# A Mamba layer's state reads: four quads on TensorE become two, and the steps of a unit are put in a new order

## What was changed

Only two quads (passes 0, 1 and 8, 9) are still lifted; the 12 other passes are read by GpSimd and totalled by TensorE. GpSimd drives passes 0, 1, 4, 5, 8, 9 and 12 in place of eight others, VectorE the nine that are left. Two additions that TensorE did into PSUM by an identity matrix, followed by a copy on ScalarE, become one `tensor_tensor` each on VectorE: `delta` (twice in a unit) and the residual (once in a unit). The steps of a unit stand at other passes on all engines, and the four transposed blocks of a quad are lifted, copied and multiplied one in each of four passes.

```diff
-    LIFTED = (0, 4, 8, 12)
+    LIFTED = (0, 8)
-    POOL_DRIVES = (2, 3, 6, 7, 10, 11, 14, 15)
-    POOL_PLAN = {0: (3,), 3: (6,), 4: (7,), 7: (10,), 8: (11,), 11: (14,), 13: (15,), 15: (NI + 2,)}
+    POOL_DRIVES = (0, 1, 4, 5, 8, 9, 12)
+    POOL_PLAN = {0: (4,), 1: (5,), 6: (8, 9), 8: (12,), 14: (NI, NI + 1)}
 GpSimd
-                    if k == 12 and u + 1 < NU:
+                    if k == 10 and u + 1 < NU:
                         take_dx(u + 1)
 VectorE
+            def take_delta(u, h):
+                bank = (bank_b, bank_a)[h]
+                dve.wait_ge(dt_ln, DI * u + h + 1)
+                nc.vector.tensor_tensor(delta[:, u % 2, h, :], bank[:], dt_ln1p[:, h, :],
+                                        ALU.add).then_inc(delta_ready, 1)
+            def add_out(u):
+                dve.wait_ge(out_ready, u + 1)
+                nc.vector.tensor_tensor(x_res[:, u, :], bank_b[:], x_res[:, u, :], ALU.add).then_inc(x_ready, 1)
-                    if k == 2 and u > 0:
+                    if k == 4 and u > 0:
                         take_y(u - 1, 1)
-                    if k == 10:
+                    if k == 12:
                         take_y(u, 0)
                     scan(u, k)
-                    if k == 0 and u + 2 < NU:
+                    if k == 3 and u + 2 < NU:
                         front.vector_stats(dve, u + 2)
+                    if k == 6 and nxt:
+                        take_delta(u + 1, 0)
+                    if k == 8 and nxt:
+                        take_delta(u + 1, 1)
+                    if k == 10 and u > 0:
+                        add_out(u - 1)
 TensorE
-                    if k == 8 and nxt:
-                        sum_delta(u + 1, 0)
-                    if k == 10 and nxt:
-                        sum_delta(u + 1, 1)
-                add(bank_b[:], consts["ident"][:], x_res[:, u, :], start=True)
+                    for q, k0 in enumerate(LIFTED):
+                        v, t = divmod(u * NI + k - k0 - 2, NI)
+                        if v >= 0 and t < TU:
+                            lift(v, q, t)
...
 ScalarE
                         for q, k0 in enumerate(LIFTED):
-                            if k == k0 + 2:
-                                copy_lift(u, q, g)
-                            if k == k0 + 3:
-                                copy_lift(u, q, GS + g)
-                    if k == 3 and nxt:
+                            v, t = divmod(u * NI + k - k0 - 3, NI)
+                            if g == 0 and v >= 0 and t < TU:
+                                copy_lift(v, q, t)
+                    if k == 2 and nxt:
                         silu(u + 1)
-                    if k == 5:
+                    if k == 6:
                         copy_dx(u, 1)
-                    if k == 7 and nxt:
+                    if k == 5 and nxt:
                         softplus_dt(u + 1, 0)
-                    if k == 9 and nxt:
+                    if k == 7 and nxt:
                         softplus_dt(u + 1, 1)
-                    if k == 8 and nxt:
-                        copy_delta(u + 1, 0)
-                    if k == 10 and nxt:
-                        copy_delta(u + 1, 1)
-                    if k == 10 and u > 0:
-                        copy_out(u - 1)
-                    if k == 13 and nxt:
+                    if k == 14 and nxt:
                         copy_dx(u + 1, 0)
...
```

More of the change, by code:

```diff
@@ L832, in mamba_layer @@
         (xt_ready, z0_ready, z1_ready, z0_copied, z1_copied, c0_ready, c1_ready, xc_ready, gate_ready,
-         bm_ready, dt0_ready, dt1_ready, dt_abs, dt_relu, dt_exp, dt_ln, delta_summed, delta_ready, dx_ready,
+         bm_ready, dt0_ready, dt1_ready, dt_abs, dt_relu, dt_exp, dt_ln, delta_ready, dx_ready,
          dx_copied, y_taken, y_turned, y_copied, out_ready, x_ready) = (m.sem(n) for n in (
@@ L836, in mamba_layer @@
              "gate_ready", "bm_ready", "dt0_ready", "dt1_ready", "dt_abs", "dt_relu", "dt_exp", "dt_ln",
-             "delta_summed", "delta_ready", "dx_ready", "dx_copied", "y_taken", "y_turned", "y_copied", "out_ready",
+             "delta_ready", "dx_ready", "dx_copied", "y_taken", "y_turned", "y_copied", "out_ready",
              "x_ready"))
@@ L926, in _ @@
             take_dx(0)
-            drive(0, 2)
+            drive(0, 0)
+            drive(0, 1)
             for u in range(NU):
@@ L936, in _ @@
                         mask_b(u)
-                    if k == 5 and u + 2 < NU:
+                    if k == 4 and u + 2 < NU:
                         front.gpsimd_rstd(pool, u + 2)
-                    if k == 12 and u + 1 < NU:
+                    if k == 10 and u + 1 < NU:
                         take_dx(u + 1)
@@ L979, in take_y @@
                 dve.wait_ge(summed, reads_to(u, h * NJ + NJ - 1))
+                dve.wait_ge(multiplied, TU * (NQ * u + NQ // DI * (h + 1)))
                 dve.wait_ge(gate_ready, u + 1)
@@ L982, in take_y @@
                 nc.vector.tensor_tensor(y_gated[:], ps_y[:], z_gate[:, u % NZ, h, :], ALU.mult).then_inc(y_taken, 1)
-            drive(0, 0)
-            drive(0, 1)
+            def add_out(u):
+                dve.wait_ge(out_ready, u + 1)
+                nc.vector.tensor_tensor(x_res[:, u, :], bank_b[:], x_res[:, u, :], ALU.add).then_inc(x_ready, 1)
+            take_delta(0, 0)
+            take_delta(0, 1)
             for u in range(NU):
+                nxt = u + 1 < NU
                 for k in range(NI):
-                    if k == 2 and u > 0:
+                    if k == 4 and u > 0:
                         take_y(u - 1, 1)
-                    if k == 10:
+                    if k == 12:
                         take_y(u, 0)
@@ L993, in _ @@
                         drive(u, k + 2)
-                    if k + 2 - NI in DVE_DRIVES and u + 1 < NU:
+                    if k + 2 - NI in DVE_DRIVES and nxt:
                         drive(u + 1, k + 2 - NI)
                     scan(u, k)
-                    if k == 0 and u + 2 < NU:
+                    if k == 3 and u + 2 < NU:
                         front.vector_stats(dve, u + 2)
+                    if k == 6 and nxt:
[4 more added lines that the diff above has]
+                        add_out(u - 1)
             take_y(NU - 1, 1)
+            add_out(NU - 1)
         @block.tensor
@@ L1045, in dt_matrix @@
                     pe.wait_ge(xc_ready, u + 1)
-                    after(pe, y_copied, DI * (u - 1))
                 else:
@@ L1051, in dt_matrix @@
                 op.then_inc(sem, 1)
[L1053 to L1057, removed]
             def skip_term(u, h):
@@ L1101, in turn_y @@
                     after(pe, x_ready, u)
-                else:
-                    pe.wait_ge(xc_ready, min(u + 3, NU))
+                elif u + 2 < NU:
+                    pe.wait_ge(delta_ready, DI * (u + 2) + 1)
                 for t in range(TU):
@@ L1110, in project_out @@
                 pe.wait_ge(y_copied, DI * (u + 1))
-                pe.wait_ge(delta_ready, min(DI * (u + 2) + 1, DI * NU))
-                add(bank_b[:], consts["ident"][:], x_res[:, u, :], start=True)
                 for j in range(TU):
                     for h in range(DI):
-                        op = add(bank_b[:, j * P:(j + 1) * P], y_t[:, h, j * P:(j + 1) * P], w_out[:, h, :],
-                                 stop=h == DI - 1)
+                        op = mm(bank_b[:, j * P:(j + 1) * P], y_t[:, h, j * P:(j + 1) * P], w_out[:, h, :],
+                                h == 0, h == DI - 1)
                 op.then_inc(out_ready, 1)
@@ L1128, in _ @@
             dt_matrix(0, 1)
-            sum_delta(0, 0)
-            sum_delta(0, 1)
             transpose(1)
@@ L1140, in _ @@
                 for k in range(NI):
-                    if k % NJ == 2:
+                    if k % NJ == 4:
                         skip_term(u, k // NJ)
                     for q, k0 in enumerate(LIFTED):
-                        if k == k0 + 2:
-                            lift(u, q, 0)
-                            lift(u, q, 1)
-                        if k == k0 + 3:
[L1148 to L1154, removed]
-                    if k == 8 and nxt:
-                        sum_delta(u + 1, 0)
-                    if k == 10 and nxt:
-                        sum_delta(u + 1, 1)
+                        v, t = divmod(u * NI + k - k0 - 4, NI)
+                        if v >= 0 and t < TU:
+                            multiply(v, q, t)
                     v, j = (u, k - LAG) if k >= LAG else (u - 1, k + NI - LAG)
@@ L1163, in _ @@
                         conv(u + 1, 1, (2, 3))
-                    if k == 4 and u > 0:
-                        turn_y(u - 1, 1)
[L1166 to L1169, removed]
-                    if k == 7 and nxt:
-                        dt_matrix(u + 1, 1)
+                    if k == 4 and nxt:
+                        b_matrix(u + 1)
+                    if k == 4 and nxt:
+                        dt_matrix(u + 1, 0)
```

(79 more changed lines are left out.)

## The program it belongs to

```python
xc, z = jnp.split(x @ W_in, 2, axis=-1)            # 256 channels each
xc = silu(causal_conv4(xc) + conv_b)
B_ssm = (xc @ W_xproj)[..., D_STATE:]               # 16 states
delta = jax.nn.softplus(xc @ W_dt + b_dt)
deltaA = jnp.exp(delta[..., None] * -jnp.exp(A_log))
dx = delta * xc
def step(s, t):
    s = dA_t * s + dx_t[:, :, None] * B_t[:, None, :]
    y = jnp.einsum('bdn,bn->bd', s, B_t) + Dp * x_t
    return (s, y)
y = ys * jax.nn.silu(z)
x = x + y @ W_out
```

## The kernel as it stood

| | before |
|---|---|
| time, median of 3 runs | 1422.81 us (1422.48 to 1423.54) |
| the profiled execution's own time | 1417.86 us |
| its span | 1416.1 us |
| VectorE busy | 1205.2 us (85%) |
| TensorE matmul busy | 1120.6 us (79%) |
| GpSimd busy | 1012.8 us (72%) |
| ScalarE busy | 949.6 us (67%) |
| granted TensorE clock, mean | 0.932 |

### Profiler output for the unedited kernel

The page is one execution under the profiler, slowest core; times in us unless marked ns, Lnnn a source line. Parts: engine busy times, 40 slices in busy tenths (PEclk is TensorE's granted clock), DMA queues, the critical chain, the costliest instruction groups (busy, mean ns, idle before and its releaser), DMA issues. The chain is left out here.

```text
span 1416.1 us, 22493 instructions
## 1 busy us (share of the span) xinstructions
PE 1120.6 (79%) x7360; PEld 751.3 (53%) x7360; DVE 1205.2 (85%) x1628; ACT 949.6 (67%) x1701; POOL 1012.8 (72%) x771
## 2 busy tenths in 40 slices
PE   5998999597777877778787788878778787776778
PEld 3776766474444545545454454546455454544556
DVE  4999999884588989888888988889898898989788
ACT  3444444484676776877677686867868687685486
POOL 5878878692566767676775867776686677767686
PEclk9999999798889999999999998999999998997989
DMA  4000000000330320303023030311303032130002
GB/s 166 2 0 0 0 0 0 1 2 0 134 136 1 134 114 22 135 1 135 31 105 135 1 135 0 136 63 73 135 1 135 1 135 94 43 135 1 1 23 97
DMA packets 20994, 87.35 MB, mean 62 GB/s; under 512 B 4896, under 2 KB 5664, under 8 KB 12576
## 3 DMA queue, kind: packets, MB, share of 16 engines
q1 hardware_dynamic: 20896, 86.10, 15.4%
HBM read 81.37 MB, written 4.72 MB: 61 GB/s over the span
## 5 line engine op out<-in xcount | busy, mean ns | idle before, releaser
L974 DVE TENSOR_TENSOR_SCAN mamba_states<-mamba_decay,mamba_states 128x512 f32<-128x512 f32 x512 | 587.3, 1209 | 71.6 <-ACT mamba_decay L1284 71.5
L923 POOL TENSOR_TENSOR mamba_states<-mamba_states,mamba_b_all 128x1024 f32<-128x1024 f32 x128 | 305.0, 2383 | 274.2 <-DVE mamba_states L974 257.6
L1284 ACT ACTIVATE mamba_decay<-mamba_delta,mamba_a_neg 128x510 f32<-128x510 f32 x512 | 345.6, 688 | 158.2 <-DVE mamba_states L974 157.8
L962 DVE TENSOR_TENSOR mamba_states<-mamba_ps_dx,mamba_b_all 128x1024 f32<-128x1024 f32 x128 | 260.5, 2036 | 58.4 <-ACT mamba_ps_dx L1265 58.4
L917 POOL TENSOR_TENSOR mamba_states<-mamba_dx,mamba_b_all 128x1024 f32<-128x1024 f32 x128 | 304.0, 2375 | 0.1
L1082 PE MATMUL mamba_ps_st<-ident,mamba_states 128*128 128x128 f32 x1024 | 169.0, 290 | 134.3 <-ACT mamba_lifted_st L1276 121.5
L1082 PEld LDWEIGHTS mamba_ps_st<-ident,mamba_states 128*128 128x128 f32 x1024 | 114.9, 146 | 195.0 <-DVE mamba_states L974 101.2
L1276 ACT COPY mamba_lifted_st<-mamba_ps_st 128x512 f32<-128x512 f32 x256 | 149.1, 582 | 73.9 <-PE mamba_ps_st L1082 73.5
L1007 PE MATMUL mamba_ps_y<-ident,mamba_states 128*128 128x128 f32 x1024 | 157.5, 308 | 4.4 <-POOL mamba_states L923 4.3
L625 PE MATMUL att_ps_sum<-att_kv,att_triangle 128*128 128x288 f32 x512 | 142.0, 410 | 18.1 <-POOL att_kv L495 17.3
L1007 PEld LDWEIGHTS mamba_ps_y<-ident,mamba_states 128*128 128x128 f32 x1024 | 136.6, 161 | 35.3 <-issue 25.5
(11 more groups left out here) (141 smaller groups left out, 1881.8 us busy)
## 6 DMA issues: line engine op xcount, KB each, us to landing
mamba_b_all<-b_rows SPq DMA_DIRECT2D x64, 1024.0 KB, 8.1
mamba_b_diag<-b_rows SPq DMA_DIRECT2D x128, 64.0 KB, 8.3
out_x<-x_res SPq DMA_DIRECT2D x16, 256.0 KB, 2.0
x_res<-in_x SPq DMA_DIRECT2D x1, 3584.0 KB, 13.7
x_res<-in_x SPq DMA_DIRECT2D x1, 512.0 KB, 3.8
conv_w<-in_conv_w SPq DMA_DIRECT2D x1, 512.0 KB, 4.0
b_rows<-mamba_b_t SPq DMA_DIRECT2D x16, 32.0 KB, 1.6
w_in<-in_W_in SPq DMA_DIRECT2D x1, 256.0 KB, 9.2
```

Source lines behind the costliest of these rows:

```text
L923: nc.gpsimd.tensor_tensor(states[:, k % NSC], states[:, k % NSC], b_all[:, u % 2, GS * j:GS * (j + 1), :], ALU.mult).then_inc(read_out, 1)
L962: nc.vector.tensor_tensor(pair(k), ps_dx[:].unsqueeze(1).broadcast_to([P, GS, UC]), b_all[:, u % 2, GS * j:GS * (j + 1), :], ALU.mult).the ...
L974: nc.vector.tensor_tensor_scan(flat, decay[:, n % ND].rearrange("p s t -> p (s t)"), flat, 0.0, ALU.mult, ALU.add).then_inc(scanned, 1)
L1284: nc.scalar.activation(decay[:, n % ND, :, 1:SEQ], seqs(delta[:, u % 2, h, :])[:, :, 1:SEQ], ACT.Exp, scale=a_neg[:, h, GS * j + g:GS * j ...
```

## On the chip

Change in run time: -5.5%.

The changed kernel takes 1344.93 us, the median of 4 runs (1344.02 to 1346.04), against 1422.7 us before: a ratio of 0.9453 (95% interval 0.9436 to 0.9469), 78 us less. The profiled execution has a span of 1343.3 us, 72.8 us less than before.

What follows compares the result with a forecast made beforehand. VectorE was taken to set the pace in the Mamba layer: 61.0 + 4.1 - 6.0 = 59.1 us a unit, 1.9 less, times 16 about 31 us, plus a few for overlapping records: 1387 us, range 1366 to 1413.

Steps and rivals of the forecast that it cites:

- one more drive, 2.04 us: On VectorE in every Mamba unit: a ninth drive adds 2.04 us, all of it on the path.
- about 1.7 of the 7.7 us of VectorE's idle time in a unit: VectorE in a Mamba unit: the new order removes most idle time, keeping about 1.7 of 7.7 us.
- The waits for the copied `dx` and for the gating: VectorE's drives' wait for `ps_dx` should vanish, and the gating's wait too, coming two passes later; no separate size.
- The wait for decays: VectorE's scans waited about twice a unit, up to 3.5 us; the new order was to meet this cause.
- silu fits beside the statistics, a gating and a drive: ScalarE's silu comes while VectorE has these three steps before the next scan needs a decay; no separate size.
- the summed gain of 31 us: Whole kernel: 1.9 us less a unit, times 16, about 31 us.
- The additions: VectorE, each unit: three additions out of PSUM, each taken at 0.68 us like the gating, all on the path.
- GpSimd: Four more reads and one drive less, about 7 us more a unit, about 50 of 59; drives come early enough.
- The forecast's way to a slower kernel: GpSimd delays drives or slots, VectorE's idle time stays, 16 times 4.1 us comes on top: 1488 us; slower 0.10.

## Review

### Why the prediction missed, though the direction was right

The main cause of the measured outcome is the price of VectorE's drive: it fell from 2.04 to 1.20 us, because the change took VectorE off the slots that are written at a step of four elements. With the layout of the slots alone changed in the kernel before (which then adds up the wrong states), the same 128 drives fell to 1.21 us each and the time to 1371.2 us. With the drives alone swapped between GpSimd and VectorE, the kernel before took 1367.4 us, 54 of the 78 us. With the step put back into the changed kernel, all of the gain went (1423.8 us against 1422.7 before).

- **The step that failed first: "one more drive, 2.04 us".** The prediction priced the ninth drive, and the eight that remained, by the mean of the drives before. All of those wrote interleaved slots, and none of those after does. Eight drives of 2.04 us are 16.3 us a unit, nine of 1.205 are 10.8: a gain of 5.5 us where a loss of 2.0 was booked, 7.5 us a unit or 120 us in 16 units. The profile's row names tile, shape and type, and these were the same; the step stood only in the code.
- **The step that failed second: about 1.7 of the 7.7 us of VectorE's idle time in a unit were to be left.** The unit kept 5.9 us, so 4.2 us a unit or 67 us were missing from the gain. The waits for the copied `dx` and for the gating did vanish, as forecast. The wait for decays stayed at 59.7 / 13.8 = 4.3 us a unit, against 66.2 / 14.1 = 4.7. The prediction had asked how long ScalarE would compute (silu fits beside the statistics, a gating and a drive) and not what ScalarE would wait for: a copy of B, whose product TensorE reached late, as it stood behind a lift that itself waited for ScalarE (5.25 to 5.58 us in the units from 430 to 1170 us of the span), and behind steps that TensorE then ran at a granted clock of 0.50. With that product one pass earlier the wait for decays fell from 64.0 to 4.2 us and the time to 1307.05 us. A new wait, 1.3 us a unit for softplus ahead of the first addition, was not foreseen either.
- The two misses have opposite signs: the summed gain of 31 us, 120 more and 67 less make 84, near the 78 measured. So the forecast came as near as 42 us because one error hid a part of the other.
- **The additions held**: 2.0 us a unit, forecast as three of 0.68.
- **GpSimd held**: it was busy 1103.1 us against 1012.8, 5.6 us a unit more where about 7 was forecast, and VectorE waited for its drives only 1.4 us in the whole span. The forecast's way to a slower kernel, GpSimd delaying drives or slots so that VectorE's idle time only changes its name, did not come about: the wait for decays that stayed was ScalarE's and TensorE's doing.

The parts of the change depend on each other. With the drives alone swapped in the kernel before, VectorE waited more for ScalarE: the scans' wait for decays rose from 71.5 to 149.7 us. The fewer lifted quads and copies, the additions and the new order gave no gain with the dear drives (1423.8 against 1422.7 us), but 22.5 us beside the cheap ones (1367.4 to 1344.9 us). Which of these parts gave the 22.5 us was not tried.

### What to carry to other kernels

When a change moves an operation to other tiles, read the step of its views in the code before you take its price from a row: two rows with one shape and type can differ by 1.7 times. If a layout is needed for one consumer, let the engine write it that does not pay for it. And when you walk through an engine's order, ask at each small step ahead of a critical one what it waits for, not only how long it runs.

### What the runs showed of the hardware

- VectorE's `tensor_tensor` over 128 x 1024 float32 took 2.04 us when its output stood at a step of 16 bytes and 1.20 us when it was contiguous, with inputs from the same tiles. The Trainium skill, "Advanced Engine Details and Errata", section "SBUF Cachelines", describes lines of 16 bytes and a penalty when each access falls on another one; by that, an output at this step should be slower, and on VectorE's drive the trace agrees (2.04 against 1.20 us). No other step was run, so whether the length of such a line is the reason here stays open.
- GpSimd hardly paid: its drive took 2.375 us on plain and 2.40 us on interleaved slots. VectorE's scan, in place at that step, hardly did either: 1.209 us on average with half of the scans interleaved and 1.204 us with none. For these two the measurement decides against a general price of such a step.
- The mean granted TensorE clock of the profiled execution was lower after (0.891) than before (0.932) while the time fell by 5.5%: a faster clock is not what gained. It mattered at one place all the same: after a stand of 5.45 us TensorE's granted clock was 0.50, the level of 1.2 GHz, for 5.2 us, and a total of eight matmuls took 1.97 us there against 1.09 us at a granted clock of 1.00, while ScalarE, and behind it VectorE's scan, waited.
